# A mixture-of-experts tail with at most two adding scatters in flight in place of three

**Profiler page.** One profiled execution on the slowest core, in us unless ns is written; L12 is line 12 of the kernel. 1 busy time (PEld: TensorE's weight loads), 2 busy tenths in 40 slices (PEclk: granted clock), 3 DMA queues, 4 the chain that ended last, 5 costly groups with the idle time before them and its releaser, 6 DMA issues.

```text
span 845.5 us, 21026 instructions
## 1 busy us (share of the span) xinstructions
PE 807.9 (96%) x5961; PEld 760.5 (90%) x5962; DVE 611.0 (72%) x1722; ACT 432.8 (51%) x1184; POOL 395.5 (47%) x567
## 2 busy tenths in 40 slices
PE   8999999999999999999999999999988999999990
PEld 7889999999999999999999999999987899999990
DVE  4547788878788877878887788888666566666660
ACT  4353744546273554637355463735332466766660
POOL 3342223543435344444525444452445367777776
PEclk9899999999999999999999999999999999999995
DMA  9567682846647283664738365573499466777760
GB/s 269 200 205 242 246 285 69 287 143 209 234 156 274 93 297 116 235 211 168 268 107 300 103 248 204 175 272 104 191 425 330 118 116 120 124 124 125 121 103 6
DMA packets 105673, 161.19 MB, mean 191 GB/s; under 512 B 10672, under 2 KB 69616, under 8 KB 104752
## 3 DMA queue, kind: packets, MB, share of 16 engines
q1 hardware_dynamic: 79616, 115.62, 41.0%
q0 software_dynamic: 15792, 35.17, 16.7%
q10 hardware_dynamic: 10224, 9.89, 4.4%
HBM read 50.14 MB, written 112.47 MB: 192 GB/s over the span
## 4 chain that ended last, share of the span: by engine, by line
PE 57%; DVE 17%; issue 10%; POOL 5%; ACT 4%; DMA 3%; SPq 2%; POOLq 1%; DVEq 0%; another core or an unknown queue 0%; ACTq 0%
PE ps L795 49%; DVE stat L1465 3%; POOL out L786 3%; PE ps L1028 3%; PE ps L806 3%; DVE y L1476 3%; DVE xn L1476 2%; PE ps L1133 1%; DMA out<-narrow,sidx 1%; PE ps L1155 1%; DVE X L1590 1%; DVE y L1756 1%; DVE mv L1469 1%; POOL rstd L607 1%; DMA b_sb<-in_b 1%
## 5 line engine op out<-in xcount | busy, mean ns | idle before, releaser
L786 POOL DMA_INDIRECT out<-narrow,sidx x79 | 122.4, 1549 | 56.0 <-DVE sidx L1854 20.0
L795 PE MATMUL ps<-w_hi,fT_hi 128*128 128x256 f32 x256 | 79.4, 310 | 1.1 <-DVE fT_lo L1483 1.1
L1206 ACT ACTIVATE xn3T<-ps 128x512 f32<-128x512 f32 x17 | 10.2, 598 | 136.2 <-issue 117.2
L1483 DVE TENSOR_TENSOR fT_lo<-relu_v,fT_hi 128x512 fp32r<-128x512 f32 x64 | 57.2, 893 | 31.0 <-ACT relu_v L1281 31.0
L1267 ACT ACTIVATE phi<-ps,nmax 128x128 f32<-128x128 f32 x256 | 72.8, 376 | 6.2 <-DVE nmax L1599 6.0
L795 PE MATMUL ps<-w_hi,fT_lo 128*128 128x256 f32 x256 | 72.2, 282 | 0.0
L795 PE MATMUL ps<-w_lo,fT_hi 128*128 128x256 f32 x256 | 72.1, 282 | 0.0
L605 POOL TENSOR_TENSOR veps<-mv,eps_ln 128x2 f32<-128x2 f32 x48 | 10.8, 225 | 126.2 <-DVE mv L1469 126.2
L795 PE MATMUL ps<-hT_hi,w_hi 128*128 128x256 f32 x256 | 67.0, 283 | 0.8 <-ACT hT_hi L1206 0.8
L1281 ACT ACTIVATE relu_v<-ps,b_sb 128x256 f32<-128x256 f32 x128 | 67.1, 524 | 0.0
L795 PE MATMUL ps<-hT_hi,w_lo 128*128 128x256 f32 x256 | 66.9, 283 | 0.0
(11 more groups left out here) (299 smaller groups left out, 2796.3 us busy)
## 6 DMA issues: line engine op xcount, KB each, us to landing
expert_rows<-zero_rows SPq DMA_DIRECT2D x16, 4352.0 KB, 15.9
narrow<-expert_rows ACTq DMA_DIRECT2D x71, 136.0 KB
expert_up_hi<-X SPq DMA_DIRECT2D x16, 352.0 KB, 2.7
e_lo<-expert_up_lo POOLq DMA_DIRECT2D x2, 2816.0 KB, 12.9
e_hi<-expert_up_hi POOLq DMA_DIRECT2D x2, 2816.0 KB, 22.2
part_raw<-in_E SPq DMA_DIRECT2D x30, 176.0 KB
expert_up_lo<-part_raw SPq DMA_DIRECT2D x15, 352.0 KB, 3.1
X<-in_x SPq DMA_DIRECT2D x16, 256.0 KB
```

Of the source, the lines that this page charges most:

```text
L786: pool.indirect_dma_start(out_rows, bass.IndirectOffsetOnAxis(sidx[:, u:u + 1], 0), yg[:, u, :], None, bounds_check=NT * P - 1, oob_is_err ...
L795: return pe.matmul(out_, lhsT, rhs, start=start, stop=stop)
L1206: return act.activation(out_, in_, ACT.Copy)
L1483: dve.tensor_tensor(dst, whole, hi.bitcast(F32), ALU.subtract).then_inc(done, 1)
```

**Starting point.**

| what | us |
|---|---|
| median of three runs | 849.95 (845.89 to 851.88) |
| the profiled execution | 847.31 |
| its span in the profile | 845.5 |
| GpSimd busy in the 79 adding scatters, L786 | 122.4, each 1.55 |
| first and last adding scatter start | 669.20 and 838.63 |

**Task.**

```python
def _L0_ffn_ref(x, Wg, W1, W2, W3):
    xf = x.reshape(-1, D)                       # 4096 x 256
    probs = jax.nn.softmax(xf @ Wg.T, axis=-1)
    topw, topi = jax.lax.top_k(probs, 2)
    topw = topw / topw.sum(axis=-1, keepdims=True)
    gates = (jax.nn.one_hot(topi, 16) * topw[..., None]).sum(axis=1)
    out = jnp.zeros_like(xf)
    for e in range(16):
        h = jax.nn.silu(xf @ W1[e]) * (xf @ W3[e])      # 176 wide
        out = out + gates[:, e:e + 1] * (h @ W2[e])
    return out.reshape(Bb, Ss, D)
...
x = x + _L0_ffn_ref(_layernorm(x), Wg, W1, W2, W3)
```

**Modification.** One constant, the number of adding scatters that may be under way, goes from 3 to 2.

```diff
     GB = 8
-    ADDING = 3
+    ADDING = 2
     SURE = SLOT_TILES - GB
```

**Outcome.** The edit cost 2.8% of the run time.

The changed kernel takes 872.99 us (869.8 to 876.6, 10 runs), the kernel before 849.5 us beside it. The ratio is 1.0285, with a 95% interval of 1.0262 to 1.0309: slower by 23.5 us. The profiled execution took 872.91 us, with a span of 871.1 us.

A forecast was written before the change was run, and what follows sets the result against it. The prediction took the adding scatters, 2.11 us a tile, to bound the kernel. A pair at 4.48 us adds 0.13 us for some 66 tiles, 8.6 us, less about a microsecond: 857 us, range 849 to 866.

The forecast's parts named there:

- The direction: Whole kernel: slower, 857 us predicted; slower by over 1% had a chance of 0.49, within 1% 0.42.
- the place: Adding scatters at the kernel's end: a slower scatter moves the end and holds TensorE back through the eight buffers.
- the form of the sum: Adding scatters: landing 3.54 plus 0.94 us to the next start, over two tiles, 2.24 us a tile against 2.11.
- the removed read buys little: SyncE's second read: off the path while a scatter is in flight, so removing it gains little.
- Two tiles will need about 3.54 + 0.94 = 4.48 us: Loop of adding scatters: mean landing plus step to next start, 0.13 us more for some 66 tiles, 8.6 us.
- The hand-over: From a scatter's landing to the start of the next but one: 0.94 us, read from one tile.
- The one tile before that already waited for the second last scatter: Earlier trace: scatter begun at 767.00 landed at 770.75, next started at 771.69; with the longest landing, 15 us in all.
- The second thing taken off: SyncE's lighter work, with shorter number rows on VectorE: about a microsecond off the sum.
- The way to the other side: SyncE's reads and scatter landings: kernel falls 9 us to 841; faster by over 1% had a chance of 0.09.
- the first half: SyncE: its two reads stretch the step between scatters from 1.85 to 2.11 us.
- its second half: Scatter landings: fewer at once land in about 3.0 us, so a pair takes 3.94 us, 1.97 a tile.

**Why the prediction missed.**

**The main cause.** Before, a scatter had to wait for the landing of the third last scatter in every case; now for the second last. A scatter needs about 3.8 us from GpSimd's start to its landing, and another 1.02 us pass until SyncE has seen it and GpSimd has begun the next. Those 4.8 us span two tiles in place of three. Two tiles took 4.23 us before, so the new loop is longer than the pace and became the pace: 2.46 us a tile against 2.11. Adding that one wait to the kernel before, with all else left, gave 877.46 us, as slow as the change's 872.99 us. With three allowed the loop has 3 x 2.11 = 6.34 us, and there a read of SyncE put into it left the time at 850.09 us.

**What was right.** The direction; the place (the adding scatters set the end, and a slower scatter isn't hidden by the eight buffers, as TensorE's fall from 39.33 to 35.33 busy us in a window of 40 shows); the form of the sum (landing plus hand-over, halved, against 2.11 us); and, as far as the runs can tell, that the removed read buys little.

**The step that failed.** "Two tiles will need about 3.54 + 0.94 = 4.48 us" put 2.24 us on a tile and 8.6 us on the kernel. The traces gave 4.93 us for two tiles, so 0.35 us more a tile and not 0.13. The landing was mis-sized most: 3.54 us was the mean of just three landings that the chain of waits before happened to show (3.38, 3.50 and 3.75). The 33 on the chain after have a median of 3.79 us and a mean of 3.90 us, raised by three of 4.9 to 5.4 us; with the median hand-over, 3.90 + 1.02 = 4.92 us. The hand-over was off by 0.08 us. Halved and times 64, the 0.45 us missing from a pair are 14.4 us. The one tile before that already waited for the second last scatter took 4.69 us from start to start; it had the whole loop in one number, and averaging it with shorter landings threw that away. It would have given 15 us, the upper part of the forecast, still some 8 us short.

The second thing taken off, about a microsecond for the lighter SyncE, can't be told from zero: with the wait alone and both reads kept the kernel took 877.46 us, and the intervals of the two ratios overlap (1.0289 to 1.0373, and 1.0262 to 1.0309). The time that the removed read freed went into waiting: SyncE waited 93.0 us for scatters in the changed kernel, and 32.8 us where the wait alone was added and both reads stayed.

**The way to the other side** was that SyncE's two reads set the old pace and that fewer scatters at once would land in about 3.0 us. The trace before bears out the first half. Its chain of waits shows SyncE between three permissions (L560; L538 is a read):

```profile
819.16 0.01 SPq L560
...
819.27 0.27 SPq L538
...
819.92 0.58 SPq L538
...
820.73 0.02 SPq L538
...
821.09 0.02 SPq L560
...
821.25 0.26 SPq L538
...
821.91 0.43 SPq L538
...
822.56 0.02 SPq L538
...
823.24 0.01 SPq L560
```

The permissions are 1.93 and 2.15 us apart, and the two reads fill about 1.5 us of each step. From tile 5 to tile 69 they came 2.11 us apart, the old pace; GpSimd started each scatter 0.5 to 1.6 us after its permission, and SyncE waited only 9.1 us for scatters in all. GpSimd's rows often name VectorE or ScalarE as what it waited for, but ScalarE had filled each of these buffers over 7 us before. So SyncE's own time per tile set the old pace by this reading; no run took a read away with three scatters allowed, so it isn't shown by a run. The way failed all the same, because with two allowed the landings, and no longer the reads, set the pace, and because its second half fell: with only one in flight the median landing was 3.76 us, against 3.79 us with two.

Take GpSimd's span of 1.55 us from 3.76 us, and 2.21 us are left between the end of that span and the landing. The Trainium skill says, in "DMA: Bandwidth & Descriptors", section "Anatomy of one DMA — SWDGE (gpsimd) path", that beside the time for its bytes a DMA of GpSimd has a nearly constant cost of about 2.0 us, most of it the receipt of the write by the target memory. The whole landing measured here, 3.76 us, is longer; the trace agrees only in that the remainder of 2.21 us is about that long and doesn't shrink in the median when the scatter is alone. Which part of the 2.21 us is the receipt no run here shows.

**What to carry to other kernels.**

A limit of N transfers in flight is a loop: landing plus hand-over, over N. Compare it with the pace of the work: here 4.8 / 3 = 1.6 us lay below 2.11 us, and a read put into that loop cost nothing; 4.8 / 2 = 2.4 us lay above it and cost 23 us, and 4.78 / 1 cost about 185 us (one run). Size it from the row of the trace that already closes the same loop, start to start, and from the spread of landings, for the late ones count in full; and keep what an engine must read ahead of the wait, not behind it. To learn whether an engine's own time per tile sets the pace, take work away from it: another order of the same work leaves that time as it was.

**What was not expected.**

A scatter alone was no faster in the median than one of two: 3.76 against 3.79 us. SyncE's read of one number, placed behind the wait, cost 0.96 us per pair; in one pair followed in the trace 0.87 us of that lay between landing and next start, where the read's long piece took 0.50 us. Around 0.65 us had been expected. And with two in flight the scatters fell into pairs by themselves, 1.85 us (GpSimd's shortest step) and then about 3 us apart, while the kernel with the added wait and both reads held more even steps of about 2.2 and 2.7 us at nearly the same price. That fits a loop over two tiles, whose length doesn't depend on how the two lie within it.
